# Near key tiles of the first attention moved to score pairs 0, 2, 4, 6 and 10, bias products moved to the second and third turn

## The chip, the cores and the metric

The kernel runs as one launch on one core of a Trainium2 chip. The metric is the device time of that launch in microseconds (us). Five engines run side by side on a core, each in its own program order, and wait for one another by semaphores: TensorE (PE; its weight loads are listed apart as PEld), VectorE (DVE), ScalarE (ACT), GpSimd (POOL) and SyncE (SP), which here only issues DMAs.

## The reference

4096 tokens of 256 features pass through an attention with relative position bias, a layer norm, two layers of windowed attention with a gated feed-forward part, and a last norm. The change is in the first attention alone, which is, for each of 16 heads of 16 features:

```
scores = q_h @ k_h.T / sqrt(16)                       # 4096 x 4096
rel    = clip(pos_key - pos_query, -64, 64) + 64
bias   = take_along_axis(q_h @ rel_pe.T, rel)         # one of 129 values, by distance
attn   = softmax(scores + bias)
out_h  = attn @ v_h
```

For a key more than 64 places away the bias depends on the query and the side alone. Only keys near the diagonal have a bias that varies with the key.

## The kernel before, in words

`attend` (L312) works through 128 chunks, a chunk being one head and 512 queries (`CH`); eight chunks make a head. A chunk `n` sees all 4096 keys as 32 tiles of 128, numbered from the chunk's own first tile, so that tiles 0 to 3 lie at the chunk's own queries, and tiles 4 and 31 are their neighbours. The keys are on the partitions and the queries on the free axis. The bias of far keys is part of the matmul's operands. The six tiles 0 to 4 and 31 need a correction near the diagonal, the near bias, which DVE adds to the scores in PSUM.

*Pairs.* The tiles are taken in the order of the list `ORDER` (L326), two at a time: 16 score pairs for a chunk. There are two PSUM score buffers of two banks. Pair `s` uses buffer `s % 2`, so TensorE may write pair `s` only when ScalarE has read pair `s - 2` (`score`, L604). If the pair holds near tiles (`NEAR_SPANS`, L330), DVE first adds the near bias (`near_add`, L809, instruction at L815). ScalarE then takes the exponential of both tiles in one instruction (`exp_pair`, L750, instruction at L755), in pair order. TensorE multiplies the results with the values, four tiles at a time (`pv_quad`, L623).

*Maxima.* The softmax shift is found ahead of time: for a coming chunk TensorE computes 32 groups of raw scores (L588, with corrections from a copied near window, L592) into three shared PSUM banks, and DVE reduces each group to one maximum (L840). `SHARED_USES` (L374) is the order in which the three banks are used, by 32 maxima, two bias products, the rows of maxima and the sum. Each use waits until the third use before it has been read.

*Turns.* The order on each engine is written out by hand. TensorE's `chunk` (L666) has eight turns, T0 to T7. A turn is one `pv_quad` (four tiles, eight records), then four slots. Each slot has one group for the maxima. The first slot of a turn also has score pair `2 * turn + 4`, and the second has pair `2 * turn + 5`. So T6 and T7 make pairs 0 to 3 of the next chunk, T0 makes pairs 4 and 5, and T1 makes pairs 6 and 7. T3 and T4 have the corrections of L592, T5 the rows of maxima, and T7 ends with the four transposes that sum up the chunk's output. At the end of T0 and T1, in all chunks up to number 118, stand the bias products (`make_bias`, L635, 16 small matmuls at L641): they make the near bias of the next head, one eighth of it per chunk. ScalarE copies them to `near_bias` (`keep_bias`, L743) behind pairs 5 and 7. GpSimd copies the near windows and the next operands (L309).

DVE's `chunk` (L859) goes through 32 slots: in each it reduces one group, and ahead of that, in the slots that `NEAR_SLOTS` (L333) names, it adds a near bias. Slots 30 and 31 add for pairs 2 and 3 of the next chunk, slots 2 and 3 for pairs 4 and 5 of this one, slot 14 for pair 10. Slots 1 and 2 also have two short steps of the chunk before (`invert`, `finish`).

SP loads the keys of two chunks ahead in four pieces. `PIECES` (L385) says after which score pair the part of the key buffer that a piece overwrites is free. It is one queue in program order: maxima's queries, four key pieces, queries, values.

The bounds of the loop over chunks matter once: one iteration holds two chunks, an even one (`par` 0, right behind the loop's branch) and an odd one (`par` 1).

Of the kernel before, what the change touches and what calls it, by code (L numbers as in the profile page):

```python
# [46 lines left out]
WIN_TILES = TILES + TPC - 1  # L47
# [264 lines left out]
def attend(nc, q_parts, k_parts, v_wide, ident, w_out_T, b_out, ident_f, out_weights, out_bias, v_bias, b_in,  # L312
# [9 lines left out]
    NEXT_GEN = CHUNKS + 1  # L322
    LEAD = 16
    TOTAL = HEADS * CHUNKS
    SLOT_SCORES = ((0, 1), (2, 3), (), ())
    ORDER = (5, 6, 7, 8, 0, 9, 1, 10, 2, 11, 3, 4, 12, 13, 14, 15, 16, 17, 18, 19, 20, 31,  # L326
             21, 22, 23, 24, 25, 26, 27, 28, 29, 30)


    NEAR_SPANS = {2: [(0, 0, 192, 1, 64)], 3: [(0, 64, 320, 2, 0)], 4: [(0, 192, 448, 3, 0)],  # L330
                  5: [(0, 320, 512, 4, 0), (1, 448, 512, 5, 0)], 10: [(1, 0, 64, 0, 192)]}
    NEAR_PAIRS = tuple(NEAR_SPANS)
    NEAR_SLOTS = {30: 2, 31: 3, 2: 4, 3: 5, 14: 10}  # L333
    ROWS_SLOT = 20
    MAX_GROUPS = TPC * (TILES // TPC)
    CLEARED = 12
# [8 lines left out]
    with ExitStack() as ctx:  # L345
# [25 lines left out]

        shared_ps = [ps(f"shared_ps{i}", [P, CH]) for i in range(3)]
        max_uses = [("max", i) for i in range(MAX_GROUPS)]
        SHARED_USES = (max_uses[:4] + [("bias", 0)] + max_uses[4:8] + [("bias", 1)]  # L374
                       + max_uses[8:ROWS_SLOT] + [("rows", 0)] + max_uses[ROWS_SLOT:] + [("sum", 0)])
        shared = lambda *use: shared_ps[SHARED_USES.index(use) % 3][:]

        def first_bank(j):
# [3 lines left out]
        out_in = sem("out_in")  # L382
        cleared = sem("cleared")
        ident_ready = sem("ident_ready")
        PIECES = ((0, 8, 5), (8, 16, 7), (16, 24, 12), (24, WIN_TILES, 15))  # L385
        keys_in = [[sem(f"keys_in{i}_{j}") for j in range(4)] for i in range(2)]
        queries_in = [sem(f"queries_in{i}") for i in range(2)]
        max_queries_in = [sem(f"max_queries_in{i}") for i in range(2)]
# [5 lines left out]
        window_ready = sem("window_ready")  # L394
# [160 lines left out]
        def _(pe):  # L555
            def bank_free(n, bias, *use):

                at = SHARED_USES.index(use) - 3
                if not bias and at >= 0 and SHARED_USES[at][0] == "bias":
                    at -= 3  # L560
                m = n if at >= 0 else n - 1
                kind, i = SHARED_USES[at]
                if kind == "max":
                    pe.wait_ge(max_read, m * MAX_GROUPS + (MAX_GROUPS + LEAD + i + 3))
                elif kind == "bias":
                    pe.wait_ge(bias_read, (m + NEXT_GEN) * 2 + (i + 1))
                elif kind == "rows":
                    pe.wait_ge(max_placed, m + 2)
                else:
                    pe.wait_ge(sum_read, m + 2)  # L570
# [33 lines left out]
            def score(n, par, c):  # L604
# [5 lines left out]
                if c % 2 == 0:  # L610
                    pe.wait_ge(exp_done, n * PAIRS + s + 1)
                tile = ORDER[c]
                cut = min(tile + 1, TPC) * P
# [21 lines left out]
            def make_bias(e, par, half):  # L635

                if half == 0:
                    pe.wait_ge(block_ready, e + 1)
                for i in range(UG):
                    u = half * UG + i  # L640
                    mm = pe.matmul(shared("bias", half)[:, i * TILES:(i + 1) * TILES],  # L641
                                   block_table[par][:, BLOCK_U - 1 - u:BLOCK_U - 1 - u + P],
                                   block_q[par][:, :, u], start=True, stop=True)
                mm.then_inc(bias_ready, 1)
# [21 lines left out]
            def chunk(n, par, bias, ahead):  # L666


                for turn in range(QUADS):
                    pv_quad(n, par, turn)  # L670
                    for i in range(4):
                        slot = 4 * turn + i
                        if slot == ROWS_SLOT and ahead:
                            if ahead == 2:
                                bank_free(n, bias, "rows", 0)
                            max_to_rows(n + 1, 1 - par)
                        max_slot(n, par, bias, slot, ahead)
                        for c in SLOT_SCORES[i]:
                            if turn < QUADS - 2:
                                score(n, par, 4 * (turn + 2) + c)  # L680
                            elif ahead:
                                score(n + 1, 1 - par, 4 * (turn - QUADS + 2) + c)
                    if bias and turn < 2:
                        bank_free(n, bias, "bias", turn)
                        make_bias(n + NEXT_GEN, (par + NEXT_GEN) % 2, turn)
                if ahead == 2:
                    bank_free(n, bias, "sum", 0)
                else:
                    pe.wait_ge(max_placed, TOTAL)
                    pe.wait_ge(sum_read, n + 1)  # L690
                sum_quadrants(n, par)
# [43 lines left out]
        @block.scalar  # L735
        def _(act):
            load_max_queries(act, 0, 0)
            act.preload_act_table(ACT.Exp)
            act.sem_inc(exp_done, 2)
            for semaphore in (out_copied, sum_read, normed, out_summed, max_rows):  # L740
                act.sem_inc(semaphore, 1)

            def keep_bias(block_no, half):  # L743
                h, b = place(block_no)
                act.wait_ge(bias_ready, block_no * 2 + half + 1)
                act.activation(near_bias[:, bass.ds(h % 2, 1), 1:TILES + 1, bass.ds(b * BLOCK_U + half * UG, UG)],  # L746
                               shared("bias", half).rearrange("p (a u j) -> p a j u", a=1, u=UG), ACT.Copy
                               ).then_inc(bias_read, 1)

            def exp_pair(n, s):  # L750
                if s in NEAR_PAIRS:
                    act.wait_ge(near_added, n * len(NEAR_PAIRS) + NEAR_PAIRS.index(s) + 1)
                act.wait_ge(scores_ready, n * PAIRS + s + 1)
                act.wait_ge(pv_done, n * QUADS + s // 2 + 1)
                act.activation(probs[s % 4][:], scores[s % 2][:], ACT.Exp).then_inc(exp_done, 1)  # L755

            def place_max(n, par):
                act.wait_ge(max_rows, n + 2)
                act.activation(queries[par][ROWS:ROWS + MROWS, :], shared("rows", 0)[ROWS:ROWS + MROWS, :], ACT.Copy
                               ).then_inc(max_placed, 1)  # L760

            def chunk(n, par, bias, more):

                for s in range(4, PAIRS):
                    if s == PAIRS - 2 and more:
                        place_max(n + 1, 1 - par)
                    exp_pair(n, s)
                    if bias and s in (5, 7):
                        if s == 5:
                            act.wait_ge(window_ready, n + 1)  # L770
                        keep_bias(n + NEXT_GEN, s // 7)
                for s in range(4):
                    if more:
                        exp_pair(n + 1, s)
                    if s == 1:
                        act.wait_ge(pv_done, n * QUADS + QUADS + 2)
                        act.wait_ge(out_summed, n + 1)
                        act.activation(out_copy[:], out_ps[:], ACT.Copy).then_inc(out_copied, 1)

            for e in range(NEXT_GEN):  # L780
                for half in range(2):
                    keep_bias(e, half)
            place_max(0, 0)
            for s in range(4):
                exp_pair(0, s)
            last_bias = (TOTAL - NEXT_GEN) // 2
            with act.Fori(0, last_bias) as m:
                for par in range(2):
                    chunk(m * 2 + par, par, True, True)
            chunk(2 * last_bias, 0, True, True)  # L790
            chunk(2 * last_bias + 1, 1, False, True)
            with act.Fori(last_bias + 1, TOTAL // 2 - 1) as m:
                for par in range(2):
                    chunk(m * 2 + par, par, False, True)
            chunk(TOTAL - 2, 0, False, True)
            chunk(TOTAL - 1, 1, False, False)

        @block.vector
        def _(dve):
# [9 lines left out]
            def near_add(n, s):  # L809
                h, c = place(n)  # L810

                dve.wait_ge(scores_ready, n * PAIRS + s + 1)
                for tile, a, b, slab, u in NEAR_SPANS[s]:
                    part = scores[s % 2][:, tile, a:b]
                    ins = dve.tensor_tensor(part, part,  # L815
                                            near_bias[:, bass.ds(h % 2, 1), bass.ds(c * TPC + slab, 1), u:u + b - a],
                                            ALU.add)
                ins.then_inc(near_added, 1)
# [1201 lines left out]
```

## Time and profile before

| what | value |
|---|---|
| device time, three runs | 5088.49, 5095.68, 5097.0 us; median 5095.68 us |
| the profiled execution, first to last instruction | 5090.4 us; no other time is given for it |
| share of the span in which an engine was busy | PE 96%, PEld 49%, DVE 80%, ACT 61%, POOL 20% |
| mean granted TensorE clock | 0.980 of full speed |

The first attention lies between about 230 us and 3550 us. Times in the rows are us from the first instruction. Matmuls are pipelined, and a row of TensorE lasts longer than the step to the next row; so this document counts from start to start, and takes the start of a `pv_quad` (the L630 rows of eight) as the start of a turn. "The even chunk" below is the one whose T0 starts at 2048.52, "the odd chunk" the one before it, with T0 at 2022.18.

### The profile page before, as it was taken

How to read it: one execution, taken by the hardware profiler on the slowest of the kernel's cores; microseconds unless marked ns; L12 is line 12 of the kernel's file. 1: busy time of each engine (PE TensorE's matmuls, PEld its weight loads, DVE VectorE, ACT ScalarE, POOL GpSimd, SP SyncE). 2: the span in 40 equal slices, each digit the busy share in tenths (PEclk: the TensorE clock that was granted, in tenths of full speed). 3: DMA queues.
4: the chain of work that ended last, by engine and by line, in shares of the span. 5: the costliest groups of instructions: out<-in, count | busy, mean ns of one | idle time of the engine just before them, and what ended most of it. 6: DMA issues, size and time to landing. Idle time of an engine off the chain costs nothing. (4 is left out here: it accounts for less than half of the span.)

```text
span 5090.4 us, 115530 instructions
## 1 busy us (share of the span) xinstructions
PE 4873.3 (96%) x33636; PEld 2498.8 (49%) x33636; DVE 4096.8 (80%) x8742; ACT 3113.8 (61%) x4636; POOL 1024.1 (20%) x828
## 2 busy tenths in 40 slices
PE   7799999999999999999999999999899989899899
PEld 4333333333333333333333333333688867688776
DVE  7588888888888888888888888897688844688755
ACT  5366666666666666666666666666666722566621
POOL 3311111111111111111111111110433310233210
PEclk8699999999999999999999999999899999999999
DMA  6422212122222221221212211122300000000000
GB/s 197 87 51 59 57 51 56 50 57 59 52 55 55 53 56 51 59 56 51 56 50 57 59 51 51 50 54 62 109 1 0 13 6 0 19 0 0 21 25 21
DMA packets 255914, 243.96 MB, mean 48 GB/s; under 512 B 86413, under 2 KB 199249, under 8 KB 253905
## 3 DMA queue, kind: packets, MB, share of 16 engines
q1 hardware_dynamic: 244592, 214.83, 16.1%
q0 software_dynamic: 8976, 26.77, 2.6%
q10 hardware_dynamic: 2256, 1.21, 0.1%
q8 instruction: 51, 0.84, 0.1%
q14 instruction: 39, 0.31, 0.0%
HBM read 210.72 MB, written 31.72 MB: 48 GB/s over the span
## 5 line engine op out<-in xcount | busy, mean ns | idle before, releaser
L840 DVE TENSOR_REDUCE group_max<-shared_ps 128x1 f32<-128x512 f32 x4048 | 2672.0, 686 | 388.7 <-PE shared_ps L588 316.6
L755 ACT ACTIVATE probs<-scores 128x1024 f32<-128x1024 f32 x2048 | 1986.8, 1022 | 985.5 <-DVE scores L815 707.1
L588 PE MATMUL shared_ps<-keys,max_queries 96*128 96x512 bf16 x4052 | 1406.8, 382 | 1.9 <-DVE group_max L840 1.0
L615 PE MATMUL scores<-queries,keys 98*128 98x512 bf16 (+3 forms) x4096 | 1224.5, 370 | 4.6 <-ACT probs L755 2.9
L630 PE MATMUL out_ps<-probs,values 128*17 128x512 f32 x8192 | 1078.9, 598 | 5.3 <-ACT probs L755 0.6
L588 PEld LDWEIGHTS shared_ps<-keys,max_queries 96*128 96x128 bf16 x4052 | 389.0, 96 | 1095.6 <-DVE group_max L840 599.4
L309 POOL TENSOR_TENSOR near_window<-near_bias,one_f 128x1536 bf16<-128x1536 f32 x128 | 351.6, 2747 | 2736.3 <-DVE max_parts L834 2127.8
L615 PEld LDWEIGHTS scores<-queries,keys 98*128 98x128 bf16 x4096 | 366.1, 98 | 304.6 <-ACT probs L755 60.6
L1608 ACT ACTIVATE sim_prob<-sim_prob,shift,norm 128x256 f32<-128x256 f32 x512 | 300.6, 591 | 23.7 <-DVE shift L1810 22.8
L641 PEld LDWEIGHTS shared_ps<-block_q,block_table 96*128 96x128 bf16 x4096 | 235.5, 114 | 106.5 <-issue 66.1
L641 PE MATMUL shared_ps<-block_q,block_table 96*128 96x32 bf16 x4096 | 274.6, 233 | 0.2
L815 DVE TENSOR_TENSOR scores<-scores,near_bias 128x192 f32<-128x192 f32 (+2 forms) x768 | 245.2, 334 | 32.2 <-PE scores L615 17.2
L630 PEld LDWEIGHTS out_ps<-probs,values 128*17 128x17 f32 x8192 | 136.1, 95 | 274.6 <-issue 232.2
L592 PE MATMUL shared_ps<-ident_b,near_window 128*128 128x128 bf16 x1524 | 252.2, 219 | 0.0
L1805 DVE CUSTOM_DVE_ANT_0 sim_prob<-quad,mask 128x256 f32<-128x256 f32 x512 | 181.8, 420 | 45.5 <-issue 45.0
L1674 ACT ACTIVATE gate<-quad,b 128x512 f32<-128x512 f32 x96 | 66.1, 689 | 236.9 <-PE quad L1529 236.9
L592 PEld LDWEIGHTS shared_ps<-ident_b,near_window 128*128 128x128 bf16 x1524 | 150.0, 98 | 121.8 <-issue 0.8
L1343 POOL TENSOR_TENSOR rot_a<-rot_a,rot_b 128x512 f32<-128x512 f32 x64 | 82.2, 1285 | 601.5 <-DVE rot_b L1736 601.5
L1587 ACT ACTIVATE squares<-bank 128x512 f32<-128x512 f32 x128 | 75.6, 591 | 202.1 <-PE bank L1403 201.8
L1541 PE MATMUL bank<-w,hidden 128*128 128x256 f32 (+1 forms) x768 | 190.5, 391 | 1.4 <-DVE hidden L1890 1.4
L1346 POOL TENSOR_TENSOR norm<-norm,layer_expo 128x16 f32<-128x16 f32 x64 | 186.4, 2912 | 11.1 <-DVE norm L1746 8.7
L746 ACT ACTIVATE near_bias<-shared_ps 128x512 f32 (+1 forms) x256 | 152.2, 595 | 50.3 <-PE shared_ps L641 50.3
(206 smaller groups left out, 5700.8 us busy)
## 6 DMA issues: line engine op xcount, KB each, us to landing
keys<-k_parts SPq DMA_DIRECT2D x384, 96.0 KB, 2.1
values<-v_wide SPq DMA_DIRECT2D x448, 68.0 KB, 1.9
keys<-k_parts SPq DMA_DIRECT2D x384, 64.0 KB, 2.0
keys<-k_parts SPq DMA_DIRECT2D x128, 132.0 KB, 2.4
head_q<-q_parts POOLq DMA_DIRECT2D x96, 128.0 KB, 5.3
keys<-k_parts SPq DMA_DIRECT2D x384, 32.0 KB, 1.8
queries<-q_parts SPq DMA_DIRECT2D x768, 16.0 KB, 1.7
max_queries<-q_parts SPq DMA_DIRECT2D x762, 16.0 KB, 1.6
```

The lines of the kernel that those rows point to most:

```text
L309: return pool.tensor_tensor(out, in_, ones[:].to_broadcast(list(in_.shape)), ALU.mult)
L588: mm = pe.matmul(bank, max_queries[par][:, t * P:(t + 1) * P], keys[par][0:ROWS, (t + TPC * g) * P:(t + TPC * (g + 1)) * P], start=True, s ...
L592: mm = pe.matmul(bank[:, pos * P:(pos + 1) * P], near_window[par][:, slab, u:u + P], ident_b[:], start=False, stop=i == len(near) - 1)
L615: mm = pe.matmul(out[:, 0:cut], keys[par][:, tile * P:(tile + 1) * P], queries[par][:, 0:cut], start=True, stop=True)
L630: mm = pe.matmul(out_ps[32 * i:32 * i + VW, :], values[par][:, ORDER[4 * q + i], :], probs[(2 * q + i // 2) % 4][:, i % 2, :], start=q == ...
L641: mm = pe.matmul(shared("bias", half)[:, i * TILES:(i + 1) * TILES], block_table[par][:, BLOCK_U - 1 - u:BLOCK_U - 1 - u + P], block_q[par ...
L755: act.activation(probs[s % 4][:], scores[s % 2][:], ACT.Exp).then_inc(exp_done, 1)
L815: ins = dve.tensor_tensor(part, part, near_bias[:, bass.ds(h % 2, 1), bass.ds(c * TPC + slab, 1), u:u + b - a], ALU.add)
L840: dve.tensor_reduce(group_max[par][:, k:k + 1], bank, AX.X, ALU.max).then_inc(max_read, 1)
L1346: pool.tensor_tensor(norm[par][:], norm[par][:], expo[:, 0:2 * LHEADS].rearrange("p (h a) -> p h a", a=1), ALU.pow).then_inc(S.norm_ready, 1)
L1541: mm = pe.matmul(res, hidden[0:rows, i, w * P:(w + 1) * P], w2[0:rows, i, :], start=i == 0, stop=i == HT - 1)
L1608: ins = act.activation(prob[:, h, :], sim[:, h, :], ACT.Exp, bias=shift[:, head:head + 1], scale=norm[par][:, head, :], accum_out=total[:, ...
```

## The change

`ORDER` puts near tile 0 into pair 0, tile 1 into pair 2, tile 2 into pair 4, tiles 3 and 4 into pair 6. Tile 31 stays in pair 10. In DVE's program the additions for pairs 0 and 2 of the next chunk stand in slots 26 and 30, those for pairs 4 and 6 in slots 2 and 6, and that for pair 10 stays in slot 14. The addition for pair 0 also waits for `window_ready`. The bias products stand at the end of T1 and T2 in place of T0 and T1, their use of the shared banks moves to match, and ScalarE's copies of them stand behind pairs 7 and 9 in place of 5 and 7. The first key piece is loaded after pair 6 in place of pair 5. The number of instructions of each kind is the same except for the added wait.

```diff
-    ORDER = (5, 6, 7, 8, 0, 9, 1, 10, 2, 11, 3, 4, 12, 13, 14, 15, 16, 17, 18, 19, 20, 31,
+    ORDER = (0, 5, 6, 7, 1, 8, 9, 10, 2, 11, 12, 13, 3, 4, 14, 15, 16, 17, 18, 19, 20, 31,
              21, 22, 23, 24, 25, 26, 27, 28, 29, 30)
-    NEAR_SPANS = {2: [(0, 0, 192, 1, 64)], 3: [(0, 64, 320, 2, 0)], 4: [(0, 192, 448, 3, 0)],
-                  5: [(0, 320, 512, 4, 0), (1, 448, 512, 5, 0)], 10: [(1, 0, 64, 0, 192)]}
+    NEAR_SPANS = {0: [(0, 0, 192, 1, 64)], 2: [(0, 64, 320, 2, 0)], 4: [(0, 192, 448, 3, 0)],
+                  6: [(0, 320, 512, 4, 0), (1, 448, 512, 5, 0)], 10: [(1, 0, 64, 0, 192)]}
-    NEAR_SLOTS = {30: 2, 31: 3, 2: 4, 3: 5, 14: 10}
+    NEAR_SLOTS = {26: 0, 30: 2, 2: 4, 6: 6, 14: 10}
-        SHARED_USES = (max_uses[:4] + [("bias", 0)] + max_uses[4:8] + [("bias", 1)]
-                       + max_uses[8:ROWS_SLOT] + [("rows", 0)] + max_uses[ROWS_SLOT:] + [("sum", 0)])
+        SHARED_USES = (max_uses[:8] + [("bias", 0)] + max_uses[8:12] + [("bias", 1)]
+                       + max_uses[12:ROWS_SLOT] + [("rows", 0)] + max_uses[ROWS_SLOT:] + [("sum", 0)])
-        PIECES = ((0, 8, 5), (8, 16, 7), (16, 24, 12), (24, WIN_TILES, 15))
+        PIECES = ((0, 8, 6), (8, 16, 7), (16, 24, 12), (24, WIN_TILES, 15))
# TensorE, chunk
-                    if bias and turn < 2:
-                        bank_free(n, bias, "bias", turn)
-                        make_bias(n + NEXT_GEN, (par + NEXT_GEN) % 2, turn)
+                    if bias and turn in (1, 2):
+                        bank_free(n, bias, "bias", turn - 1)
+                        make_bias(n + NEXT_GEN, (par + NEXT_GEN) % 2, turn - 1)
# ScalarE, chunk
-                    if bias and s in (5, 7):
-                        if s == 5:
+                    if bias and s in (7, 9):
+                        if s == 7:
                             act.wait_ge(window_ready, n + 1)
-                        keep_bias(n + NEXT_GEN, s // 7)
+                        keep_bias(n + NEXT_GEN, s // 9)
# VectorE, near_add
                 dve.wait_ge(scores_ready, n * PAIRS + s + 1)
+                if s == 0:
+                    dve.wait_ge(window_ready, n + 1)
```

## Rows read from the trace of the kernel before

**Rows 1.** Windows with, without bias products: us, busy PE PEld DVE ACT POOL, clock.
```profile
2000.00:2270.00 270.00, 269.62 (x1886) 103.71 (x1878) 235.87 (x452) 182.84 (x208) 42.56 (x34) 1.00 0.22 54
3400.00:3500.00 100.00, 97.53 (x602) 32.73 (x599) 91.01 (x175) 65.65 (x72) 10.99 (x4) 1.00 0.21 54
```

**Rows 2.** Source view of L778, once per chunk: durations, first and last start.
```profile
L778 ACT ACTIVATE out_copy<-out_ps x128: 597/597/603, 232.6 to 3549.3; 128x512 f32<-128x512 f32 x128
```

**Rows 3.** The page's costliest groups: the exponentials, with ScalarE's idle time before them.
```profile
L755 ACT ACTIVATE probs<-scores 128x1024 f32<-128x1024 f32 x2048 | 1986.8, 1022 | 985.5 <-DVE scores L815 707.1
```

**Rows 4.** Timeline, TensorE with bias products: odd chunk's T0, T3, even chunk's T0 to T3.
```profile
2022.18 1.05 PE L630 MATMUL out_ps<-probs,values 128*17 128x512 f32 x8
...
2032.72 1.05 PE L630 MATMUL out_ps<-probs,values 128*17 128x512 f32 x8
...
2048.52 1.05 PE L630 MATMUL out_ps<-probs,values 128*17 128x512 f32 x8
...
2052.42 1.05 PE L630 MATMUL out_ps<-probs,values 128*17 128x512 f32 x8
...
2056.27 1.05 PE L630 MATMUL out_ps<-probs,values 128*17 128x512 f32 x8
...
2059.09 1.05 PE L630 MATMUL out_ps<-probs,values 128*17 128x512 f32 x8
```

**Rows 5.** Timeline, TensorE without bias products: an even chunk's T0 to T2, an odd T1.
```profile
3461.75 1.05 PE L630 MATMUL out_ps<-probs,values 128*17 128x512 f32 x8
...
3464.57 1.05 PE L630 MATMUL out_ps<-probs,values 128*17 128x512 f32 x8
...
3466.59 0.60 PE L615 MATMUL scores<-queries,keys 98*128 98x512 bf16 x2 [0.24 <-ACT probs L755]
...
3467.56 0.61 PE L615 MATMUL scores<-queries,keys 98*128 98x512 bf16 x2
...
3468.53 1.05 PE L630 MATMUL out_ps<-probs,values 128*17 128x512 f32 x8
...
3489.84 1.05 PE L630 MATMUL out_ps<-probs,values 128*17 128x512 f32 x8
...
3493.46 1.05 PE L630 MATMUL out_ps<-probs,values 128*17 128x512 f32 x8
```

**Rows 6.** Timeline, VectorE and ScalarE in that even chunk: addition and exponential of pair 4.
```profile
3464.89 0.43 DVE L815 TENSOR_TENSOR scores<-scores,near_bias 128x256 f32<-128x256 f32 x1 [0.24 <-issue]
...
3465.51 3.82 ACT L755 ACTIVATE probs<-scores 128x1024 f32<-128x1024 f32 x4 [2.16 <-DVE scores L815]
```

**Rows 7.** Timeline, odd chunk's T6 and T7: turn starts, pairs 2 and 3, exponentials.
```profile
2042.15 1.05 PE L630 MATMUL out_ps<-probs,values 128*17 128x512 f32 x8
...
2044.08 1.94 ACT L755 ACTIVATE probs<-scores 128x1024 f32<-128x1024 f32 x2 [0.90 <-PE scores L615]
...
2044.98 1.05 PE L630 MATMUL out_ps<-probs,values 128*17 128x512 f32 x8
...
2046.19 0.22 PE L615 MATMUL scores<-queries,keys 98*128 98x128 bf16 x1
...
2046.84 0.27 PE L615 MATMUL scores<-queries,keys 98*128 98x256 bf16 x1
...
2048.19 1.94 ACT L755 ACTIVATE probs<-scores 128x1024 f32<-128x1024 f32 x2 [1.50 <-DVE scores L815]
```

**Rows 8.** Timeline, even chunk's T0: the reduction that frees the bias product's bank.
```profile
2050.62 0.66 DVE L840 TENSOR_REDUCE group_max<-shared_ps 128x1 f32<-128x512 f32 x1
...
2051.42 1.07 PE L641 MATMUL shared_ps<-block_q,block_table 96*128 96x32 bf16 x16
```

**Rows 9.** Timeline, the moved queues: key loads, window copy, the group that uses it.
```profile
2026.12 17.13 SPq L434 DMA_DIRECT2D keys<-k_parts  x12
...
2057.31 2.75 POOL L309 TENSOR_TENSOR near_window<-near_bias,one_f 128x1536 bf16<-128x1536 f32 x1 [40.46 <-ACT near_bias L746]
...
2063.14 0.39 PE L588 MATMUL shared_ps<-keys,max_queries 96*128 96x512 bf16 x1
```

## The prediction

> **What bounds the kernel now.** I read the windows first, to see which engine fills the attention. Over 270 us with bias products TensorE is busy 269.6 us at full granted clock, VectorE 235.9 and ScalarE 182.8 [rows 1]. Busy time of pipelined matmuls hides short waits, so the next view is the timeline from start to start. There are 127 periods of (3549.3 - 232.6) / 127 = 26.12 us [rows 2]; a fixed cost per chunk counts some 120 times. The page's groups then show that ScalarE idles 707 us for near additions [rows 3], and that harms nobody as long as its exponentials end before TensorE wants the score buffer back. So the reader is to look for the slack between an exponential and the pair that overwrites its buffer, two pairs later.
>
> A turn without extras takes 2059.09 - 2056.27 = 2.82 us (even chunk's T2) [rows 4]. With a bias product T0 takes 3.90 and T1 takes 3.85, so a product costs 1.08 in T0 and 1.03 in T1. T0 to T2 together take 10.57 in the even and 10.54 in the odd chunk.
>
> **The change part by part.** It has two effects on the path; the others are covered.
>
> *T0 loses its bias product.* What happens then stands in this trace already, in the chunks behind number 118, which have none. There T0 takes 2.82, and T1, whose own work is a plain 2.82, takes 3.96 in an even chunk and 3.62 in an odd one [rows 5]. The cause: pair 4 has a near addition in slot 2, which begins 3464.89 - 3461.75 = 3.14 into T0, behind the maxima and short steps that VectorE does first. Its exponential starts at 3465.51 and, at 1.02 each [rows 3], ends at 3466.53 [rows 6]. Pair 6 overwrites that buffer, and TensorE starts it at 3466.59, 0.06 later; a turn in step has its first pair 2046.19 - 2044.98 = 1.21 behind its start [rows 7], here at 3465.78, so 0.81 is lost. Pair 7 waits likewise, for pair 5 [rows 5]. The bias product in T0 has covered this so far: with its extra 1.08, T1 stays at 3.85 with its own product in it. Slot 2 and tile 2 in pair 4 stay where they are, so the changed chunks do what the bias-free ones do now.
>
> With the products back in T1 and T2 the changed chunk is, even: T0 2.82, T1 3.96 + 1.03 = 4.99, T2 2.82 + 1.08 = 3.90, together 11.71 against 10.57, +1.14. Odd: 2.82 + 3.62 + 1.03 + 3.90 = 11.37 against 10.54, +0.83. For T2 I take the dearer product, since its bank again hangs on the reduction two slots earlier, as in T0, where the reduction ends at 2051.28 and the product starts at 2051.42 [rows 8]. With 60 even and 59 odd chunks that have a product: 68.4 + 49.0 = 117.4 us.
>
> *Pair 0 gets a near addition, in T6.* Today pairs 0 and 1 need none: their exponentials start 2044.08 - 2042.15 = 1.93 into T6 and both are over at 3.87. Pairs 2 and 3 overwrite those buffers at 4.04 and 4.69, counted from T6 too, so there is slack [rows 7]. The trace of before shows no addition in slot 26, the third of T6, but one in slot 30, the third of T7, in the same place behind two reductions; there the exponentials start 2048.19 - 2044.98 = 3.21 into the turn. Taken over to T6, pair 0 ends at 3.21 + 1.02 = 4.23 and pair 1 at 3.21 + 1.94 = 5.15. Pair 2 then waits 4.23 + 0.06 - 4.04 = 0.25; pair 3 would follow at 4.94 and waits until 5.21, another 0.27. T7 grows by 0.52, in 127 chunks 66.0 us. Bounds: nothing, if the addition came early enough to stay in the slack; or 0.34 more (the difference of 3.96 and 3.62, where the even chunk's addition sits 0.24 in issue behind the loop's branch [rows 6]) in one chunk of two, 64 x 0.34 = 22 us more. Slot 30 is the nearest row and shows no such pause, so I take 0.52.
>
> *VectorE is relieved* of the additions in slots 3 and 31 and gets them back in 6 and 26. Slot 3 lies behind slot 2, so it can't hasten pair 4; slot 31 lies just ahead of T0. Bounds: nothing, or the whole 0.43 of such an addition [rows 6] off the wait in T1, 119 x 0.43 = 51 us. I take nothing: the first reduction of T0 needs the first group of T0, which TensorE writes only behind that turn's `pv_quad`. The addition of pair 6 in slot 6 delays pairs 6 and 7, which pairs 8 and 9 overwrite in T2; by the same count as in T6 that could bite, but T1 is now long (4.65 to 4.99 with its product behind the groups), which covers it.
>
> *Covered moves.* ScalarE's bias copies come a turn later, where it has idle time; their waiting position is behind pairs 7 and 9, and behind them queue pairs 8 and 10, needed a turn later. The window copy on GpSimd, which waits for the last bias copy once in eight chunks, starts 1.04 into T2, ends at 2060.06 and is used at 2063.14: 3.08 of room [rows 9]. It moves 3.90 later against T2's start, its user 1.08, so 0.26 is left; if that is gone, 16 such chunks lose some tenths each, at most 8 us. The added wait on `window_ready` is for a copy of an earlier chunk; queued behind it is the addition itself and all further reductions, but it is fulfilled long before. On SP the first key piece now follows pair 6 in place of pair 5: its loads start 0.04 into T1 now [rows 9] and would start at most 2.7 in (pair 6 begins 2.02 into a T1 that waited [rows 5], and takes about 0.6). The group that uses them stands 2063.14 - 2052.42 = 10.7 behind T1's start and moves later by 2.2, so the cover hardly shrinks; the pieces behind it in the queue wait for pairs 7, 12 and 15 anyway. The split matmuls of tiles 0 to 2 keep their column count. The start of the attention adds one such wait, below 2 us.
>
> *Sum.* 117.4 + 66.0 = 183.4 us: the profiled span of 5090.4 goes to 5273.8, and the median of the runs shown, 5095.7, which lies 5.3 above that span, to 5279.
>
> *The clock.* TensorE waits longer at two places of each chunk. The bias-free stretch has a wait of 0.8 to 1.14 in each T1 [rows 5] and its granted clock is still 1.00, the 2.4 GHz level [rows 1]. The Trainium skill (TensorE: Matmul & The Clock Gate, "Loop structure matters more than you think") says that a loop nest with waits between its matmuls can let TensorE's clock fall to half. By the row the sum stays 183; by that rule there would be a further loss, taken up as a rival.
>
> **The rivals.**
> *The addition of pair 0 stays in the slack (10%).* For it: the two waits are only a quarter of a us each. Against: the same place in T7 shows 3.21, and 1.28 of delay meets slacks of 1.1 and 0.8. Then +117: 5213.
> *VectorE's relief reaches pair 4 (5%).* For it: 0.34 to 0.43 of work leaves T7. Against: the first reduction of T0 depends on TensorE. 183 - 51: 5228.
> *The other side: the additions spread to every other pair free TensorE (5%).* VectorE would have the sum of pair 4 done before TensorE reaches pair 6, pairs 1, 3, 5 and 7 would pass without additions, and T0 to T2 would lose only the wait of 0.14 for the bias bank [rows 8]: 119 x 0.14 = 17 faster, 5079. It decides if the addition of pair 4 begins about 2.3 into T0 or earlier, not at 3.14, and pair 0's exponential stays in its slack. For it: VectorE has 34 us in 270 idle [rows 1]. Against: rows 5 show that without a product in T0 this is not so.
> *More waits (5%).* The pause in issue at slot 26 and the late window copy: 183 + 22 + 8: 5309.
> *The clock falls (2%).* One turn of each chunk at half rate: 127 x 2.82 = 358 on top, about 5637. Against: rows 1.
>
> **How the numbers follow.** 73% for both waits, as summed; its own range is 5240 to 5305 (some 0.3 per chunk to either side at most). The range from 5190 to 5325 takes in the first two rivals and the fourth and leaves out the third and the fifth and some of the tails. About 10 us (0.2%) is what a measurement of this kernel can tell from no change. Faster by more 4% and within it 3%, both from the third rival and mixtures near it; slower 93%.
>
> **What would show it.** In the changed trace T0 should take 2.82, T1 about 4.65 and 4.99, T2 about 3.9, T6 as before, and T7 0.5 more, with rows of pairs 2, 3, 6 and 7 that waited for ScalarE's exponentials; the period should go from 26.12 to about 27.56. Step one is wrong if T1 is below 4.2; step two is wrong if pair 2 starts 4.04 behind T6's start; a granted clock below 1.00 in the attention, or a group of the maxima waiting for GpSimd, would add to the sum. The forecast fails as a whole if pair 4's exponential ends before TensorE's first two slots of T1 are done.

## The result and the profile after

The changed kernel takes 5235.53 us (median of 4, 5230.87 to 5237.25) against 5095.6 for the kernel before: a ratio of 1.0277, interval 1.0263 to 1.0292. It is 140 us slower; 183 were forecast. The prediction gave 5240 to 5305 us for its own account of two waits: the time lies 4.5 us below that, and inside the wide range from 5190 to 5325. The profiled execution's span is 5233.7 us, 143.3 above that of before.

The windows with bias products (columns as in [rows 1]) and the source view of L778 (as in [rows 2]), after:

```profile
2000.00:2270.00 270.00, 261.81 (x1810) 100.58 (x1809) 225.37 (x432) 173.79 (x199) 44.22 (x36) 1.00 0.22 52
```
```profile
L778 ACT ACTIVATE out_copy<-out_ps x128: 598/606/607, 236.8 to 3695.7; 128x512 f32<-128x512 f32 x128
```

TensorE's busy time in these 270 us falls from 269.62 to 261.81: it now waits. Its granted clock stays 1.00. The period is (3695.7 - 236.8) / 127 = 27.235 us against 26.116, and 127 x 1.119 = 142 us, so the whole loss lies in the attention's chunks. The next question is which instruction waits, and for whom. The page's costliest groups, after (busy us, mean ns | idle before, releaser), and then the waits (total us, times, longest):

```profile
L755 ACT ACTIVATE probs<-scores 128x1024 f32<-128x1024 f32 x2048 | 1980.9, 1022 | 1129.7 <-DVE scores L817 1081.3
L615 PE MATMUL scores<-queries,keys 98*128 98x512 bf16 (+3 forms) x4096 | 1228.6, 371 | 109.0 <-ACT probs L755 76.0
```
```profile
PEld scores L615 <- ACT probs L755: 350.2, 662, 1.6
...
PE scores L615 <- ACT probs L755: 76.0, 195, 0.7
```

The same view of the kernel before has, for the first of these:

```profile
PEld scores L615 <- ACT probs L755: 60.6, 158, 1.2
```

The reader is to see a chain: ScalarE waits 1081 us for VectorE's near additions (707.1 in [rows 3]), and TensorE's score matmuls wait for ScalarE's exponentials 662 times instead of 158. ScalarE's own busy time has not grown. (Most of this wait stands on PEld, 350.2 us against 76.0 on PE: the rows of PEld are the weight loads of the waiting matmuls.) The timeline says where. TensorE after, an odd chunk's T0 to T3, then its T6, T7 and the even chunk's T0 to T3:

```profile
2104.57 1.05 PE L630 MATMUL out_ps<-probs,values 128*17 128x512 f32 x8
...
2107.39 1.05 PE L630 MATMUL out_ps<-probs,values 128*17 128x512 f32 x8
...
2109.07 0.61 PE L615 MATMUL scores<-queries,keys 98*128 98x512 bf16 x2 [0.31 <-ACT probs L755]
...
2110.43 0.60 PE L588 MATMUL shared_ps<-keys,max_queries 96*128 96x512 bf16 x2
2110.87 1.07 PE L641 MATMUL shared_ps<-block_q,block_table 96*128 96x32 bf16 x16
2111.87 1.05 PE L630 MATMUL out_ps<-probs,values 128*17 128x512 f32 x8
...
2115.69 1.05 PE L630 MATMUL out_ps<-probs,values 128*17 128x512 f32 x8
...
2125.12 1.05 PE L630 MATMUL out_ps<-probs,values 128*17 128x512 f32 x8
...
2127.43 0.59 PE L588 MATMUL shared_ps<-keys,max_queries 96*128 96x512 bf16 x2
2127.95 1.05 PE L630 MATMUL out_ps<-probs,values 128*17 128x512 f32 x8
...
2129.47 0.28 PE L615 MATMUL scores<-queries,keys 98*128 98x256 bf16 x1
...
2130.38 0.60 PE L615 MATMUL scores<-queries,keys 98*128 98x512 bf16 x2
2130.82 0.60 PE L588 MATMUL shared_ps<-keys,max_queries 96*128 96x512 bf16 x2
2131.26 0.60 PE L650 MATMUL shared_ps<-ident_f,out_copy 128*128 128x128 f32 x4
2131.81 1.05 PE L630 MATMUL out_ps<-probs,values 128*17 128x512 f32 x8
...
2134.64 1.05 PE L630 MATMUL out_ps<-probs,values 128*17 128x512 f32 x8
...
2136.66 0.60 PE L615 MATMUL scores<-queries,keys 98*128 98x512 bf16 x2 [0.65 <-ACT probs L755]
...
2139.45 1.05 PE L630 MATMUL out_ps<-probs,values 128*17 128x512 f32 x8
...
2143.26 1.05 PE L630 MATMUL out_ps<-probs,values 128*17 128x512 f32 x8
```

From start to start, beside the kernel before [rows 4, 7]:

| us | before odd | after odd | before even | after even |
|---|---|---|---|---|
| T0 | 3.90 | 2.82 | 3.90 | 2.83 |
| T1 | 3.81 | 4.48 | 3.85 | 4.81 |
| T2 | 2.83 | 3.82 | 2.82 | 3.81 |
| T7 | 3.54 | 3.86 | 3.40 | 3.95 |

T3 to T6 are as before. T0 to T2 lose 0.58 in an odd and 0.88 in an even chunk, T7 0.32 and 0.55. With 59 odd and 60 even chunks that have products, and 63 and 64 for T7: 59 x 0.58 + 60 x 0.88 = 87, and 63 x 0.32 + 64 x 0.55 = 55; together 142.

VectorE and ScalarE at the late places, after: the exponentials of pairs 0 and 1 in that odd chunk's T6; those of pairs 4 and 5 in the odd and the even chunk's T0; and the addition of pair 4 in that even T0.

```profile
2128.39 1.94 ACT L755 ACTIVATE probs<-scores 128x1024 f32<-128x1024 f32 x2 [2.22 <-DVE scores L817]
```
```profile
2107.99 1.94 ACT L755 ACTIVATE probs<-scores 128x1024 f32<-128x1024 f32 x2 [1.73 <-DVE scores L817]
...
2135.58 1.94 ACT L755 ACTIVATE probs<-scores 128x1024 f32<-128x1024 f32 x2 [2.09 <-DVE scores L817]
```
```profile
2134.95 0.43 DVE L817 TENSOR_TENSOR scores<-scores,near_bias 128x256 f32<-128x256 f32 x1 [0.24 <-issue]
```

Pair 4's addition starts 2134.95 - 2131.81 = 3.14 into T0, the very distance of the bias-free chunk [rows 6]. The exponential starts at 2135.58 and its first half ends at 2135.58 + 1.02 = 2136.60; pair 6 starts at 2136.66, 2.02 behind T1's start where a turn in step has 1.21. In the odd chunk the same is 1.68. In T6 pair 0's exponential starts 2128.39 - 2125.12 = 3.27 in, against 1.93 before [rows 7], so pair 2 starts at 4.35 in place of 4.04 and pair 3 at 5.26 in place of 4.69.

### The profile page after: what moved, and what is told of

Read it like the earlier page. It is cut to its first block and busy times, and to the rows that moved or that the text cites. A ratio compares the mean times of both kernels' runs of the same rounds, so it can differ in the third digit from the quotient of the medians.

```text
span 5233.7 us, 115658 instructions
## 1 busy us (share of the span) xinstructions
PE 4913.4 (94%) x33636; PEld 2500.3 (48%) x33636; DVE 4089.4 (78%) x8742; ACT 3111.4 (59%) x4636; POOL 1024.3 (20%) x828
## 3 DMA queue, kind: packets, MB, share of 16 engines
q10 hardware_dynamic: 2256, 1.21, 0.1%
## 5 line engine op out<-in xcount | busy, mean ns | idle before, releaser
L615 PEld LDWEIGHTS scores<-queries,keys 98*128 98x128 bf16 x4096 | 341.6, 98 | 523.0 <-ACT probs L755 350.2
```

The costliest lines, as they stand in the source:

```text
L615: mm = pe.matmul(out[:, 0:cut], keys[par][:, tile * P:(tile + 1) * P], queries[par][:, 0:cut], start=True, stop=True)
```

## The experiments

All were timed beside the kernel before on the same chip (5088.5 to 5089.9 us there). The theory: TensorE waits at two places that are independent of each other, ahead of pairs 6 and 7 in T1 and ahead of pairs 2 and 3 in T7, each for an exponential whose near addition comes late in VectorE's order. The rivals: **the bank**, a bias product waits for a bank of the maxima; **late reductions**, the reductions as a whole come later, so that the groups of the maxima wait for banks (Rival B of the expectations); **the numbering**, the new numbers of the near pairs do it and the products can stand anywhere (Rival A of the first two expectations); and, for the size, that the two places overlap.

**1. The bias products alone moved, near pairs as before.**

```diff
-                    if bias and turn < 2:
+                    if bias and turn in (1, 2):
```
(with the shared banks' order and the bias copies behind pairs 7 and 9, as in the change)

> The kernel before with one part of the change: the bias products at the end of T1 and T2 (with the shared banks and ScalarE's copies to match); near pairs, tile order and slots of the additions stay as before. Theory (two independent places where an exponential is late for the buffer that TensorE wants back): T0 shrinks to 2.82 us, pair 6 waits in T1, T0 to T2 take 11.1 (odd chunk) and 11.45 (even chunk), T7 stays at 3.40 to 3.54; 0.73 us on 119 chunks, about 87 us slower, 5183 us. Rival A (the numbering of the near pairs does it, the bias products can stand anywhere): 5096 us. Rival B (VectorE's lateness with the group reductions holds TensorE by the shared banks): the waits stand ahead of maxima groups (L588), not ahead of score pairs.

Measured: 5185.48 us, ratio 1.0188 (1.0171 to 1.0205), +96. T0 to T2 are 2.83, 4.54, 3.81 (odd) and 2.83, 4.86, 3.82 (even); T7 is 3.55 and 3.40 as before. TensorE in an even and an odd T1 of this kernel:

```profile
2002.33 0.60 PE L615 MATMUL scores<-queries,keys 98*128 98x512 bf16 x2 [0.65 <-ACT probs L755]
...
2029.15 0.60 PE L615 MATMUL scores<-queries,keys 98*128 98x512 bf16 x2 [0.31 <-ACT probs L755]
```

The wait stands ahead of a score pair, not of a product or a group, and is as long as in the whole change. That is against the bank and the late reductions as first causes, and 96 us without any new numbering are against the numbering as the whole cause.

**2. The near pairs alone moved earlier, bias products as before** (pairs 0, 2, 4, 5, 10).

```diff
-    NEAR_SLOTS = {30: 2, 31: 3, 2: 4, 3: 5, 14: 10}
+    NEAR_SLOTS = {26: 0, 30: 2, 2: 4, 3: 5, 14: 10}
```
(with the order and spans that belong to it)

> The kernel before with the other part as far as it goes alone: near pairs 0, 2, 4, 5, 10 (tile 0 in pair 0, tile 1 in pair 2, added in slots 26 and 30; tile 2 in pair 4 and tiles 3 and 4 in pair 5 stay in slots 2 and 3), bias products in T0 and T1 as before. Theory: only the wait of pairs 2 and 3 in T7 is added, T7 takes 3.95 (even) and 3.86 (odd) against 3.40 and 3.54; 0.43 us on 127 chunks, about 55 us slower, 5150 us, and with the other part's 87 the whole 140. Rival A (the numbering does it): nearly all of it, above 5200 us. Rival B (reductions): VectorE has one addition less in front of T0, so no slower than 5096 us.

Measured: 5141.9 us, ratio 1.0107 (1.0090 to 1.0124), +53. T7 is 3.85 (odd) and 3.94 (even), T0 to T2 as before within 0.05. The halves make 96 + 53 = 149, the whole 140: they add up within 9 us, and neither is nearly all of it. Of these, T1 in run 1 accounts for about 119 x 0.055 = 7: it is 0.06 and 0.05 longer than in the whole change.

**3. Pair 0's addition one slot earlier, in the changed kernel.**

```diff
-    NEAR_SLOTS = {26: 0, 30: 2, 2: 4, 6: 6, 14: 10}
+    NEAR_SLOTS = {25: 0, 30: 2, 2: 4, 6: 6, 14: 10}
```

> The changed kernel with the addition for pair 0 one slot earlier (25 in place of 26). Theory: pair 0's exponential starts about 2.6 into T6 in place of 3.3 and both buffers are back before TensorE's pairs 2 and 3 (4.04 and 4.69 into T6); T7 returns to 3.4 to 3.5; about 55 us off the changed kernel's 5235: 5180 us. Rival B (VectorE's amount of work before T0 counts, not the slot): 5235 us, within 10.

Measured: 5194.11 us, ratio 1.0211 (1.0194 to 1.0228), some 34 us below the changed kernel's 1.0277; 55 had been expected. VectorE in this kernel:

```profile
2022.12 0.37 DVE L817 TENSOR_TENSOR scores<-scores,near_bias 128x192 f32<-128x192 f32 x1 [0.31 <-issue]
```

T6 starts at 2019.71, so the addition starts 2.41 in, with a pause of 0.31 that it did not have in slot 26. In an even T6 of the changed kernel it starts 2.80 in, so a whole slot earlier brought 0.39. The exponential starts at 2022.68, 2.97 in. Pair 2 is in step again (2023.76, 4.05), pair 3 is not: 2.97 + 1.94 + 0.06 = 4.97, where it stands at 2024.68, against 4.69. T7 is 3.57 (even) and 3.61 (odd). So the place of the wait is right, and two pairs depend on one addition with different slack.

**4. Pair 4's addition one slot earlier, in the changed kernel.**

```diff
-    NEAR_SLOTS = {26: 0, 30: 2, 2: 4, 6: 6, 14: 10}
+    NEAR_SLOTS = {26: 0, 30: 2, 1: 4, 6: 6, 14: 10}
```

> The changed kernel with the addition for pair 4 one slot earlier (1 in place of 2). Theory: pair 4's exponential starts about 2.7 into T0 in place of 3.4 to 3.8, pairs 6 and 7 no longer wait and T1 falls from 4.48 and 4.81 to about 3.75; 0.9 us on 119 chunks, about 107 us off the changed kernel's 5235: 5128 us. Rival B (amount of work, reductions late): 5235 us, within 10, with the wait moved to the maxima groups.

Measured: 5153.95 us, ratio 1.0131 (1.0114 to 1.0148), some 74 below the changed kernel; 107 had been expected. T1 is 4.14 (even) and 3.93 (odd). TensorE in the even T1, which starts at 2032.72, and VectorE beside it:

```profile
2033.93 0.60 PE L615 MATMUL scores<-queries,keys 98*128 98x512 bf16 x2
...
2034.80 0.60 PE L615 MATMUL scores<-queries,keys 98*128 98x512 bf16 x2
2035.24 0.60 PE L588 MATMUL shared_ps<-keys,max_queries 96*128 96x512 bf16 x2
2035.86 1.07 PE L641 MATMUL shared_ps<-block_q,block_table 96*128 96x32 bf16 x16
```
```profile
2033.25 2.48 DVE L842 TENSOR_REDUCE group_max<-shared_ps 128x1 f32<-128x512 f32 x4
```

Pair 6 starts 1.21 in: its wait is gone, so it was the addition in slot 2. Pair 7 keeps 0.21. Then the product starts 0.62 behind the groups in place of 0.44. VectorE runs four reductions without a break, until 2035.73; the product starts 0.13 behind. That is the bank, real but second: it only shows once the first wait is taken away.

**5. Both of these together.**

```diff
-    NEAR_SLOTS = {26: 0, 30: 2, 2: 4, 6: 6, 14: 10}
+    NEAR_SLOTS = {25: 0, 30: 2, 1: 4, 6: 6, 14: 10}
```

> The changed kernel with both additions a slot earlier (pair 0 in slot 25, pair 4 in slot 1). Theory: the two places are independent, so the two gains add: the changed kernel is 140 us above the one before, slot 25 took 36 of it and slot 1 took 76, about 28 us are left above before (ratio 1.005). Rival (the two waits are one chain, TensorE's delay in T7 is what makes T1 late): the gains overlap and 60 us or more are left (ratio 1.012 or above).

Measured: 5117.31 us, ratio 1.0059 (1.0044 to 1.0075), +28.8 above before; 111 below the change where runs 3 and 4 make 34 + 74 = 108. So the two waits are independent, within the intervals of some 8 us to either side of each run, and the rival of one chain (60 us or more left) falls.

**6. Pair 0's addition one slot later, in the changed kernel.**

```diff
-    NEAR_SLOTS = {26: 0, 30: 2, 2: 4, 6: 6, 14: 10}
+    NEAR_SLOTS = {27: 0, 30: 2, 2: 4, 6: 6, 14: 10}
```

> The changed kernel with the addition for pair 0 one slot later (27 in place of 26). Theory: pair 0's exponential moves by one reduction, from 3.3 to about 3.9 into T6, there is no slack left, so pair 2 and T7 move by the whole 0.5 to 0.6 us in 127 chunks: about 65 us above the changed kernel, 205 above before (ratio 1.040). Rival B (VectorE's amount of work counts, not the slot): as the changed kernel, ratio 1.027 to 1.028.

Measured: 5306.95 us, ratio 1.0427 (1.0411 to 1.0443), 76 above the changed kernel. TensorE in one T7:

```profile
2029.74 1.05 PE L630 MATMUL out_ps<-probs,values 128*17 128x512 f32 x8
...
2031.91 0.28 PE L615 MATMUL scores<-queries,keys 98*128 98x256 bf16 x1 [0.79 <-ACT probs L755]
```

T7 grows to 4.48 to 4.51. The addition moved from 25 over 26 to 27 gives +34 and then +76: the first step was shortened by the pause and by slack, the second costs 0.6 per chunk (127 x 0.6 = 76), about the length of a reduction in run 4 (2.48 / 4 = 0.62).

**7. Where do odd and even differ? The two short steps put later, in the changed kernel.** In an even chunk pair 4's addition has 0.24 us in issue behind `finish`, in an odd one it follows at once.

```diff
-                    if before and slot in (1, 2):
-                        (invert, finish)[slot - 1](n - 1)
+                    if before and slot in (10, 11):
+                        (invert, finish)[slot - 10](n - 1)
```

> The changed kernel with the two short steps (invert, finish) in slots 10 and 11 in place of 1 and 2. Theory: what stands on VectorE ahead of pair 4's addition sets the wait of pair 6 in T1; without them the addition starts 0.2 us (odd) to 0.5 us (even) earlier and T1 falls by as much, about 45 us off the changed kernel, 95 above before (ratio 1.018 to 1.019). Rival (the addition itself or ScalarE's two exponentials set it): no more than 10 us off, ratio 1.0255 or above.

Measured: 5196.1 us, ratio 1.0212 (1.0196 to 1.0227), 33 below the changed kernel; 45 had been expected. T1 is 4.33 and 4.34: odd and even are now alike. VectorE, in two successive T0, an even and an odd one, which start at 2003.99 and 2031.17:

```profile
2006.67 0.42 DVE L817 TENSOR_TENSOR scores<-scores,near_bias 128x256 f32<-128x256 f32 x1
...
2033.84 0.42 DVE L817 TENSOR_TENSOR scores<-scores,near_bias 128x256 f32<-128x256 f32 x1
```

The addition starts 2.68 and 2.67 in (3.14 and 2.81 in the change). The two short steps and the pause behind them are the whole difference of the parities in T1.

**8. The same edit in the kernel before** (short steps in slots 9 and 10).

```diff
-                    if before and slot in (1, 2):
-                        (invert, finish)[slot - 1](n - 1)
+                    if before and slot in (9, 10):
+                        (invert, finish)[slot - 9](n - 1)
```

> The kernel before with nothing of the change, but with the two short steps of VectorE for the chunk before (invert, finish) in slots 9 and 10 in place of 1 and 2. Theory: the reduction of slot 1, which frees the bank of T0's bias product, comes 0.08 us earlier, and the addition of pair 4 about 0.2 (odd chunk) to 0.5 us (even chunk, whose pause in issue stands behind the wait of finish); T0 loses 0.08 and an even chunk's T1 its two waits of 0.06: some 13 us faster than before (ratio 0.9975). Rival (no wait of TensorE hangs on these steps, or slots 9 and 10 delay the reductions of T2): within 0.2%.

Measured: 5092.77 against 5088.5 us, ratio 1.0008 (0.9999 to 1.0017): the expected gain missed. T0 stays 3.88 to 3.89, since the reduction that frees the bias bank starts when TensorE's group is there, 0.43 behind the start of the group's matmul, and the short steps held it by 0.02 at most. And once in eight chunks, where GpSimd copies the window at that moment, T3 takes up to 3.27 in place of 3.06 and T4 3.68 in place of 3.33. VectorE and GpSimd there:

```profile
2058.06 0.17 DVE L851 RECIPROCAL inv_sum<-out_sum 128x4 f32<-128x4 f32 x1
...
2058.73 1.18 DVE L856 TENSOR_TENSOR tokens<-out_sum,inv_sum 128x64 f32 x1
```
```profile
2057.08 2.75 POOL L309 TENSOR_TENSOR near_window<-near_bias,one_f 128x1536 bf16<-128x1536 f32 x1 [40.40 <-ACT near_bias L746]
```

`finish` takes 1.18 us in place of 0.22, and ends at 2059.91, 0.08 behind the copy (2057.08 + 2.75 = 2059.83). The reciprocal, with one input, and the reduction between them, from PSUM, ran beside the same copy at their usual length. The Trainium skill (SBUF — State Buffer, "SBUF: two separate sides") says that VectorE and GpSimd share a port pair, and that of a VectorE operation with two inputs in SBUF and a GpSimd operation that reads SBUF the one that starts first holds the pair for its whole instruction, while the other waits. This trace agrees: `finish` came second, and took 1.18 against 0.22.

**9. The same edit clear of that copy** (kernel before, short steps in slots 6 and 7).

> The kernel before with the two short steps in slots 6 and 7, in T1, where GpSimd never copies. The run with slots 9 and 10 had one chunk in eight in which the second short step took 1.18 us in place of 0.22 while GpSimd's window copy ran, with T3 and T4 of that chunk 0.21 and 0.35 longer. Theory: that loss of 16 x 0.56 = 9 us goes, the even chunk's T1 (3.81 in place of 3.85) and the bias-free chunks' T1 (3.5 in place of 3.6 to 4.0) keep their gain; 5 us faster than before (ratio 0.999), too small to be told from no change, but some 9 us faster than with slots 9 and 10 (ratio 1.0008). Rival (the lost 9 us had another cause): the median stays at or above the one with slots 9 and 10.

Measured: 5087.81 against 5089.92 us, ratio 0.9992 (0.9983 to 1.0001): not told from no change. The source view of L856 in it:

```profile
L856 DVE TENSOR_TENSOR tokens<-out_sum,inv_sum x128: 211/215/225, 243.0 to 3547.4; 128x64 f32 x124, 128x64 f32<-128x64 f32 x4
```

No `finish` is above 225 ns here, where run 8 has them up to 1184: the long ones came from the overlap. That this is the whole of the difference between runs 8 and 9 is not settled, as their intervals meet.

**10. The changed layout with all three improvements** (slots 25 and 1, short steps in 10 and 11).

> The changed kernel with everything early: pair 0's addition in slot 25, pair 4's in slot 1, the two short steps (invert, finish) in slots 10 and 11. Theory: with both additions early 28 us were left above before; the reduction of slot 5, which frees the bank of the bias product in T1, now comes up to 0.2 us earlier, so T1 falls by 0.1 to 0.2 in 119 chunks, and 5 to 15 us above before are left (ratio 1.001 to 1.003). Rival (the changed layout can be brought below the one before): ratio under 0.998.

Measured: 5111.85 us against 5089.92, ratio 1.0043 (1.0029 to 1.0057). That is 22 us above before, where 5 to 15 had been expected. T1 is 4.01 (even) and 3.89 (odd), T7 3.58 and 3.61. What is left stands in T1 and T7, where runs 3 and 4 had left pair 3's wait and the bank wait. No version tried is told faster than the kernel before.

## Why the prediction was right in its place and too high in its size

*Pair 4 uncovered: right in place and size.* Pair 6 starts 2.02 and 1.68 into T1, as the bias-free chunks do [rows 5, 6]. Runs 1 and 4 show it apart: it comes with the move of the products alone, and goes with pair 4's addition one slot earlier.

*The products put back in T1 and T2: the term that was mis-sized.* The forecast took 1.03 and 1.08, from their old turns. In T1 it costs 0.92 (the product starts 0.44 behind the last groups and runs 1.00 up to `pv_quad`, where a plain turn needs 0.52 from groups to `pv_quad`: 2127.43 to 2127.95). In T2 it costs 3.81 - 2.82 = 0.99. The old durations contained waits that belonged to the old places: T0's bank wait [rows 8], and what T1 already lost to ScalarE. To charge "the dearer product" to T2 was wrong, as its product does not wait there: T2 is a plain turn plus the product's own time. Pair 7 comes another 0.06 earlier than in the bias-free rows, where pair 5 still has an addition. Together that is 0.25 to 0.26 per chunk, 119 x 0.255 = 30 us.

*Pair 0 late in T6: right in place, half of it mis-sized.* Its exponential starts 3.36 (even) and 3.27 (odd) into the turn; slot 30 had given 3.21. T7 was to lose 0.52 in each chunk; it lost 0.55 and 0.32. In the odd chunk pair 3 is 5.26 - 4.69 = 0.57 late, even more than forecast, but the turn's tail is shorter: 0.88 in place of 0.95 from pair 3 to the sum's transposes, and from these to the next `pv_quad` 0.55 in place of 0.73. The transposes in the odd chunk of before, whose next `pv_quad` starts at 2048.52:

```profile
2047.79 0.66 PE L650 MATMUL shared_ps<-ident_f,out_copy 128*128 128x128 f32 x4
```

Every second chunk of the kernel before had this longer gap (the others 0.58), at the place where the loop returns. It is gone in the changed kernel, and run 1, which has no wait in T7, keeps its 3.55. That TensorE passes through the pause while it waits anyway would explain this; no run shows it by itself. The forecast took the lateness of one pair for that of the turn's end. 63 x 0.2 makes 13 us, less 2 for the even chunks. 30 + 11 = 41 is the whole of 183 - 142.

*What was put at nothing.* VectorE's relief did not reach pair 4: its addition starts as far into T0 as in the bias-free chunk. The moved copies, loads and the added wait cost nothing that shows: T3 to T6 are unchanged, and no group of the maxima waits for GpSimd. That a product in T1 covers the late addition of pair 6 was right, and the chunks without products show what it covers. There T2, which starts at 3560.46 in this even chunk, takes 3.22 in place of 2.82:

```profile
3560.46 1.05 PE L630 MATMUL out_ps<-probs,values 128*17 128x512 f32 x8
...
3561.80 0.61 PE L615 MATMUL scores<-queries,keys 98*128 98x512 bf16 x2
...
3563.68 1.05 PE L630 MATMUL out_ps<-probs,values 128*17 128x512 f32 x8
```
```profile
3561.79 0.11 PEld L615 LDWEIGHTS scores<-queries,keys 98*128 98x128 bf16 x2 [0.25 <-ACT probs L755]
```
```profile
3560.72 3.77 ACT L755 ACTIVATE probs<-scores 128x1024 f32<-128x1024 f32 x4 [1.28 <-DVE scores L817]
```

Pair 6's exponential ends at 3560.72 + 1.02 = 3561.74, and pair 8 starts 0.06 behind it, 1.34 into the turn in place of 1.21; pair 9 is later still. It is the same mechanism at a third place, some 3 us in nine chunks, and the forecast put it at nothing there too.

*The clock.* 1.00 in the window, with some 1.1 us of new waiting in each period of 27.2. The Trainium skill (TensorE: Matmul & The Clock Gate, "Loop structure matters more than you think") says that a loop nest with a long wait between its matmuls lets TensorE's clock fall. No such fall shows in this window, so the rival of the falling clock fell.

*The rivals.* That pair 0 stays in its slack fell with run 2 (+53 by itself). More waits fell too: pair 0's exponential starts at 3.36 and 3.27, with 0.09 between the parities and not 0.34, and the late window copy holds no group. The other side fell as well, and not only by its condition: in run 4 pair 4's addition starts 2032.18 - 2029.89 = 2.29 into an even T0, the point that the rival named, and TensorE then loses not 0.14 but 0.4 in that T1 (4.14 against 2.82 + 0.92) to pair 7 and the bank. The price was taken from the old place of the bank wait, the same mistake as with the products.

## What to carry to other kernels

A product between two turns may be what gives another engine its time: before moving it, look for a stretch of the same trace that runs without it, and read off what is late there. Work that is moved takes its own duration along, but not the waits at its old place: take its cost from issue to issue where nothing waits, and then add the waits of the new place. An exponential that comes late also delays the one behind it; in T7 both pairs waited, and the second had less slack than the first.

## What the runs showed of the hardware

VectorE's `finish`, with two inputs in SBUF, was held for 1.18 us in place of 0.22 while GpSimd's copy ran, and neighbours with one input or from PSUM were not. A near addition can start after a pause in issue, and the place decides: 0.31 (even) and 0.20 us (odd) in slot 25, behind one reduction; 0.24 in slot 2 of an even chunk, and none in an odd one; none in slot 26, behind two reductions. So a slot earlier can be worth less than a slot. What causes the pause is not shown. And some 1.1 us of added waits in each 27.2 us left the granted clock at 1.00.
